# Early-fusion transformer layer, f32, 8 cores: each merging matmul issued as four column tiles of 32

## The chip, the cores and the metric

One Trainium2 chip, all 8 cores. Each core runs the same program on 4 of the 32 images, with a copy of all weights; the cores don't speak to each other. The metric is device time in microseconds of the slowest core.

## The reference, cut to what matters

The kernel computes a patch tokenizer, attention with squared distances (8 heads), and a feed-forward layer whose weights are merged for every image from shared weights and 8 task vectors. The merging is what the change touches:

```python
gh = relu(einsum('bsd,hd->bsh', x, gfc1_w) + gfc1_b)
g = (einsum('bsh,eh->bse', gh, gfc2_w) + gfc2_b).mean(axis=1)   # gates, 8 per image
W1m = W1 + einsum('be,efd->bfd', g, tv_W1)                      # F = 2048, D = 512, E = 8
W2m = W2 + einsum('be,edf->bdf', g, tv_W2)
h = relu(einsum('bsd,bfd->bsf', x, W1m) + b1m[:, None, :])      # S = 273 tokens
out = einsum('bsf,bdf->bsd', h, W2m) + b2m[:, None, :]
```

All of it is in float32; products of large matrices are done as three fp32r products of high and low parts.

## The kernel before, in words

The program has two parts with a barrier between them. `prepare_and_attend` (to about 307 us) does tokens, attention and the sums for the gates. `feed_forward` does the merging and the feed-forward layer, in 16 chunks of 128 hidden units, and for each chunk over the core's 4 images.

Merging on TensorE (`merge`, line 1120). A task vector block is laid out so that the 128 input partitions of a matmul hold 16 rows of weights ("a stripe") for each of 8 task vectors. The moving operand `gates` is [128, 16 x 4]: the gate of a task vector and image on the diagonal of a stripe, built once (line 1364). The stationary operand is a block `tv1[:, k, g, :]` or `tv2[:, g, :]` of [128, 128] f32. One matmul writes [128, 64] f32: for 128 output partitions the 16 merged rows for 4 images. The 8 stripes of one unit `k` fill one PSUM bank, [128, 512]. Chunk 0 has 8 units and all later chunks 6, 98 units in all; the other half of W2 is merged by ScalarE (line 1278, products) and GpSimd (line 1334, sums). Only a unit's last matmul increments `merge_mm`.

What follows a unit: VectorE adds the shared weights into the bank (`add_base`, line 1395, waits for `merge_mm`), ScalarE writes the high part to SBUF (`high_part`, line 1208), VectorE the low part (`low_part`, line 1401). There are two merge banks, so the matmuls of a unit wait for the low part of the unit two before. SyncE loads the next chunk's block into the same buffer after `merge_mm` (`load_tv`).

The products of the layer: `hidden_units` (line 1134, 12 matmuls of 274 moving columns, weights read with a step of 4 elements) and `outputs` (line 1155, 12 matmuls of 274 columns).

The order on TensorE is written out by hand. Chunk 0's 8 units run back to back first. Then for each chunk `c` and image `b`: units of chunk `c + 1` named in BEFORE[b], the hidden units of the next image, units named in AFTER[b], the outputs of this image:

```python
BEFORE, AFTER = ((0,), (2,), (3,), (5,)), ((1,), (), (4,), ())
for k in BEFORE[b] if more else ():
    merge(c + 1, k)
if b + 1 < B:
    hidden_units(c, b + 1)
elif more:
    hidden_units(c + 1, 0)
for k in AFTER[b] if more else ():
    merge(c + 1, k)
outputs(c, b)
```

So each of the 90 later units stands alone between other matmuls. Ahead of chunk 0 come the products for the gates: `gate_products` with four matmuls into 128 output partitions (line 1088, `gfc2_rep`) and one (line 1090, `row_rep`, 1 row), then four into 8 output partitions (line 1088, `gfc2T`) and one (line 1090, `gate_row`), then eight fp32r matmuls of 512 columns (line 1179) and one f32 matmul from 8 rows (line 1096). In the first part, line 418 has f32 matmuls with 2 moving columns, and lines 532 and 533 f32 matmuls of 8 rows with 512 moving columns.

Of the kernel before, what the change touches and what calls it, by code (L numbers as in the profile page):

```python
# [23 lines left out]
P = 128  # L24
# [33 lines left out]
def early_fusion(nc, x, txt, tok_w, tok_b, w_qkv, w_proj, b_proj, gfc1_w, gfc1_b, gfc2_w, gfc2_b,  # L58
# [21 lines left out]
    BEGUN = 1  # L80
    PRODUCTS = 3
    HIDDEN_SLOTS = 3

    h2_dram = nc.dram_tensor("h2_scratch", (B, S, D), F32, kind="Internal").ap()
    x2_dram = nc.dram_tensor("x2_scratch", (B - 2, P, 2, DC, SE), F32, kind="Internal").ap()
# [812 lines left out]
    def feed_forward(scope):  # L898
        def sb(name, shape, dt=F32):
            return scope.enter_context(nc.sbuf_tensor(name, shape, dt))  # L900
# [7 lines left out]
        def stripes(c, k):  # L908

            return range(STRIPES) if k < DC else range((k - DC) * STRIPES, min((k - DC + 1) * STRIPES, W2_STRIPES if c else DC * STRIPES))  # L910

        def first_unit(c):
            return units(0) + (c - 1) * units(1) if c else 0
# [4 lines left out]
        gates = sb("gates", [P, STRIPE, B])  # L918
# [44 lines left out]
        def merge_bank(c, k):  # L963
            return (first_unit(c) + k) % 2 if c else k
# [4 lines left out]
        def hidden_bank(b):  # L969
            return 2 + b % 2  # L970
# [51 lines left out]
        with nc.Block() as block:  # L1022
# [58 lines left out]
            def _(pe):  # L1081
# [22 lines left out]
                def merge(c, k):  # L1104

                    if c == 0 and k == 0:
                        pe.wait_ge(first_ld, 16 * 4)
                        pe.wait_ge(gates_ready, 2)
                    if c:
                        pe.wait_ge(tv_ld[k], 16 * c)  # L1110
                    if c == 0 and k == POOL_GATES_BANK:

                        pe.wait_ge(gates_ready, 4)
                    if c:

                        pe.wait_ge(low, k + 1 if c == 1 and k < 2 else first_unit(c) + k - 1)
                    width = STRIPE * B
                    for n, g in enumerate(stripes(c, k)):
                        lhs = tv1[:, k, g, :] if k < DC else tv2[:, g, :] if g < W2_STRIPES else tv_rest[:, g - W2_STRIPES, :]
                        m = pe.matmul(ps[:, merge_bank(c, k), n * width:(n + 1) * width], lhs,  # L1120
                                      gates[:].rearrange("p f b -> p (f b)"), start=True, stop=True)
                    m.then_inc(merge_mm, 1)

                def hidden_units(c, b):
# [14 lines left out]
                def outputs(c, b):  # L1139
# [4 lines left out]
                    for u in range(2):  # L1144
# [3 lines left out]
                        for k in range(2):  # L1148
# [5 lines left out]
                            for n, (wk, hk) in enumerate(PARTS):  # L1154
                                m = pe.matmul(ps[:, 4 + dc, 0:SE], w2[c % 2][:, wk, b, dc * P:(dc + 1) * P],  # L1155
                                              hid[:, (B * c + b) % HIDDEN_SLOTS, hk, :], start=(n == 0 and c > 0), stop=(n == 2))
                        m.then_inc(ff2_mm, 1)
# [23 lines left out]
                for k in range(units(0)):  # L1181
                    merge(0, k)
                hidden_units(0, 0)
                for c in range(CHUNKS):

                    more = c + 1 < CHUNKS
                    for b in range(B):
# [9 lines that stand above are left out]
                        if not more and b:  # L1197
                            turn_rows(b - 1)
# [3 lines left out]
            def _(act):  # L1202
# [15 lines left out]
                def high_hidden(c, b):  # L1218
                    turn = B * c + b
                    act.wait_ge(relu_done, turn + 1)  # L1220
                    if turn >= HIDDEN_SLOTS:

                        act.wait_ge(ff2_mm, 2 * (turn - HIDDEN_SLOTS) + 2)
                    nc.scalar.copy(hid[:, turn % HIDDEN_SLOTS, 0, :], ps[:, hidden_bank(b), 0:SE]).then_inc(hid_high, 1)  # L1224

# [126 lines left out]
            def _(dve):  # L1352
# [50 lines left out]
                def low_hidden(c, b):  # L1403
                    turn = B * c + b
                    slot = turn % HIDDEN_SLOTS
                    dve.wait_ge(hid_high, turn + 1)
# [151 lines left out]
    ps = whole.enter_context(nc.psum_tensor("ps", [P, 8, 512], F32))  # L1558
# [16 lines left out]
    with ExitStack() as scope:  # L1575
        def placed(name, shape, dt=F32):
            return scope.enter_context(nc.sbuf_tensor(name, shape, dt))
# [5 lines left out]
        sums = [placed(f"sums{k}", [P, B, POOL_D]) for k in range(2)]  # L1583
        hid = placed("hid", [P, HIDDEN_SLOTS, 2, SE], F32R)
        PLACED = STRIPES * D + E * POOL_D + W2_STRIPES * P + 4 * D + 2 * B * POOL_D + HIDDEN_SLOTS * 2 * SE
# [78 lines left out]
```

## Time and profile before

| | us |
|---|---|
| median of 3 runs | 821.12 |
| lowest and highest | 818.88, 822.35 |
| profiled execution, span of the slowest core (core 6) | 816.6 |
| spans of the 8 cores in it | 808.9 to 816.6 |
| granted TensorE clock, mean of the 8 cores | 0.940 to 0.949 |

The span runs from the first to the last instruction of the program on one core; a run's time holds a few us around it. PE is TensorE's matmuls and PEld its weight loads; the ends of matmuls are modelled, and start times are records. A group of matmuls in the order of time therefore ends later than its last start by the length of one record, and the next group may start before that end.

### The profile page before, as it was taken

The numbers are of one execution on the slowest core, as the hardware profiler recorded it, in microseconds if no ns is written. First come the engines' busy times: TensorE is split into PE (matmuls) and PEld (weight loads), VectorE is DVE, ScalarE is ACT, GpSimd is POOL, SyncE is SP. The second block draws the span as 40 slices with busy tenths as digits, with TensorE's granted clock in tenths as the row PEclk, the third lists the DMA queues.
The fourth block names the chain that finished last, engine by engine and source line by source line (L and its number), as shares of the span: only waits on it lengthen the run. The fifth ranks groups of instructions, "written<-read, shape, count | busy, mean of one in ns | idle before, by whom it ended". The sixth has DMA issues, their size and how long they took to land.

```text
span 816.6 us, 13110 instructions; the slowest of 8 cores (808.9 to 816.6 us)
## 1 busy us (share of the span) xinstructions
PE 760.2 (93%) x4736; PEld 704.7 (86%) x4736; DVE 531.8 (65%) x929; ACT 471.7 (58%) x1071; POOL 331.4 (41%) x261
## 2 busy tenths in 40 slices
PE   3788999999999979999999999999999999999990
PEld 2467878878878768999999999999999999999990
DVE  2584764673671533545887787788778878877648
ACT  3445725644655611455766767676767677676443
POOL 0323111210110010265666656566666666566305
PEclk9898999999998975579999999999999999999995
DMA  8600012001007006155535643654465355444103
GB/s 240 201 1 1 1 35 87 1 23 68 1 1 259 1 28 244 56 201 183 188 122 181 199 164 114 219 183 133 152 206 178 130 183 192 166 136 133 54 3 110
DMA packets 25218, 97.54 MB, mean 119 GB/s; under 512 B 3250, under 2 KB 3378, under 8 KB 21826
## 3 DMA queue, kind: packets, MB, share of 16 engines
q1 hardware_dynamic: 25154, 96.71, 35.9%
q8 instruction: 38, 0.62, 0.3%
q14 instruction: 26, 0.21, 0.1%
HBM read 89.98 MB, written 6.72 MB: 118 GB/s over the span
## 4 chain that ended last, share of the span: by engine, by line
PE 59%; DVE 2%; ACT 1%; issue 0%; DVEq 0%
PE ps L1120 23%; PE ps L1134 23%; PE ps L1155 12%; PE ps L1153 1%; PE ps L1179 0%; DVE out_stats L1466 0%; DVE tv_pool L1476 0%; DVE tv L1483 0%; PE ps L1171 0%; ACT sums L1249 0%; DVE products L1490 0%; ACT tv_pool L1237 0%; PE ps L1088 0%; DVE tv L1490 0%; DVE shifts L1461 0%
## 5 line engine op out<-in xcount | busy, mean ns | idle before, releaser
L1334 POOL TENSOR_TENSOR sums<-sums,products 128x512 f32<-128x512 f32 x210 | 269.5, 1302 | 197.1 <-ACT products L1278 189.8
L1120 PE MATMUL ps<-gates,tv 128*128 128x64 f32 x1536 | 194.3, 284 | 0.0
L1120 PEld LDWEIGHTS ps<-gates,tv 128*128 128x128 f32 x1536 | 193.6, 204 | 0.1
L1278 ACT ACTIVATE products<-tv_pool,pool_gates 128x256 f32<-128x256 f32 x420 | 186.6, 501 | 0.3 <-POOL sums L1334 0.3
L1208 ACT CAST w<-ps 128x512 fp32r<-128x512 f32 x98 | 74.4, 759 | 111.0 <-DVE ps L1395 109.3
L1155 PE MATMUL ps<-hid,w 128*128 128x274 f32 x768 | 113.7, 295 | 0.0
L1155 PEld LDWEIGHTS ps<-hid,w 128*128 128x128 f32 x768 | 103.7, 192 | 0.0
L1401 DVE TENSOR_TENSOR w<-ps,w 128x512 fp32r<-128x512 f32 x98 | 80.3, 819 | 34.8 <-ACT w L1208 34.8
L1134 PE MATMUL ps<-x,w 128*128 128x274 f32 x384 | 98.4, 408 | 0.0
L1134 PE MATMUL ps<-xT,w 128*128 128x274 f32 x384 | 98.3, 405 | 0.0
L1134 PEld LDWEIGHTS ps<-xT,w 128*128 128x128 f32 x384 | 92.6, 329 | 0.0
L1134 PEld LDWEIGHTS ps<-x,w 128*128 128x128 f32 x384 | 92.6, 329 | 0.0
L1395 DVE TENSOR_TENSOR ps<-ps,base 128x512 f32<-128x512 f32 x98 | 68.5, 699 | 33.2 <-PE ps L1120 30.7
L1419 DVE TENSOR_TENSOR acc<-ps,acc 128x546 f32<-128x546 f32 x120 | 84.0, 722 | 1.6
L320 POOL TENSOR_TENSOR h<-h,norm_bias 98x512 f32<-98x512 f32 (+1 forms) x12 | 15.0, 1276 | 140.4 <-DVE rows L735 140.4
L1437 DVE SCALAR_TENSOR_TENSOR sums<-tv_pool,pool_gates,base 128x256 f32<-128x256 f32 x60 | 70.9, 1218 | 0.0
L814 DVE RECIPROCAL denoms<-denoms 128x274 f32<-128x274 f32 x16 | 29.9, 1867 | 61.2 <-ACT denoms L601 61.2
L1407 DVE TENSOR_TENSOR hid<-ps,hid 128x274 fp32r<-128x274 f32 x64 | 28.4, 443 | 61.2 <-ACT hid L1224 61.2
L1216 ACT ACTIVATE ps<-ps,biases 128x274 f32<-128x274 f32 x64 | 29.6, 463 | 62.3 <-PE ps L1134 62.2
L586 ACT ACTIVATE probs<-ps,exp_bias,exp_scale 98x274 f32<-98x274 f32 (+1 forms) x96 | 54.9, 580 | 14.9 <-PE ps L439 13.0
L458 PE MATMUL ps<-probs,v 98*128 98x274 f32 (+1 forms) x192 | 60.5, 403 | 3.1 <-DVE denoms L817 3.1
L390 PE MATMUL ps<-tok_wT,patches 128*98 128x512 f32 x144 | 39.7, 436 | 14.0 <-ACT tok_wT L651 12.5
(165 smaller groups left out, 941.8 us busy)
## 6 DMA issues: line engine op xcount, KB each, us to landing
tv<-tv_W SPq DMA_DIRECT2D x90, 512.0 KB, 5.0
tv_pool<-tv_W_pool SPq DMA_DIRECT2D x16, 1024.0 KB, 5.1
base<-shared_W SPq DMA_DIRECT2D x16, 512.0 KB, 4.8
raw_patches<-x SPq DMA_DIRECT2D x4, 588.0 KB, 5.2
x_scratch<-xT SPq DMA_DIRECT2D x2, 1096.0 KB, 6.0
x<-x_scratch SPq DMA_DIRECT2D x2, 1096.0 KB, 11.1
v<-w_qkv SPq DMA_DIRECT2D x2, 1024.0 KB, 14.4
tv<-tv_W SPq DMA_DIRECT2D x1, 2048.0 KB, 11.2
```

The lines of the kernel that those rows point to most:

```text
L458: m = pe.matmul(ps[:, PV_BANKS[hd % 3], 0:SE], v[p][0:n, s, hd, :], probs[0:n, hd % PROBS, s, :], start=(s == 0), stop=(s == NT - 1))
L586: nc.scalar.activation(probs[0:n, hd % PROBS, s, :], ps[0:n, k % 2, 0:SE], ACT.Exp, bias=exp_bias[p][0:n, s, hd:hd + 1], scale=exp_scale[p ...
L1120: m = pe.matmul(ps[:, merge_bank(c, k), n * width:(n + 1) * width], lhs, gates[:].rearrange("p f b -> p (f b)"), start=True, stop=True)
L1134: m = pe.matmul(ps[:, hidden_bank(b), 0:SE], w1[c % 2][:, wk, dc, :, b], x2[b][:, xk, dc, :], start=(n == 0), stop=(n == 3 * DC - 1))
L1155: m = pe.matmul(ps[:, 4 + dc, 0:SE], w2[c % 2][:, wk, b, dc * P:(dc + 1) * P], hid[:, (B * c + b) % HIDDEN_SLOTS, hk, :], start=(n == 0 an ...
L1208: nc.scalar.copy(merged(c, k, 0), in_bank(c, k)).then_inc(high, 1)
L1278: nc.scalar.activation(products[:, n // 2 % PRODUCTS, k], tv_pool[tc % 2][:, e], ACT.Copy, scale=pool_gates[:, 2 * pair + k, e:e + 1]).the ...
L1334: nc.gpsimd.tensor_tensor(total, total, products[:, m % PRODUCTS], ALU.add).then_inc(pooled, 1)
L1395: dve.tensor_tensor(in_bank(c, k), in_bank(c, k), shared.unsqueeze(2).to_broadcast([P, shared.shape[1], B]), ALU.add).then_inc(based, 1)
L1401: dve.tensor_tensor(merged(c, k, 1), in_bank(c, k), merged(c, k, 0).bitcast(F32), ALU.subtract).then_inc(low, 1)
L1419: dve.tensor_tensor(acc[:, b, 2 * u:2 * u + 2, :], ps[:, output_banks(u), 0:S], before, ALU.add).then_inc(added, 1)
L1437: dve.scalar_tensor_tensor(total, tv_pool[c % 2][:, e], pool_gates[:, b, e:e + 1], total if e else base[c % 2][:, 1, W2_D:], ALU.mult, ALU ...
```

## The change

Each matmul of `merge` becomes four. Matmul number `at` takes 32 of the 128 columns of the stationary operand, the whole moving operand, and writes 32 of the 128 output partitions of the same bank and columns. The increment of `merge_mm` sits on the last of the four of the last stripe. Nothing else differs.

```diff
--- before.py
+++ after.py
@@ -80,6 +80,7 @@
     BEGUN = 1
     PRODUCTS = 3
     HIDDEN_SLOTS = 3
+    COLUMNS = 32
 
     h2_dram = nc.dram_tensor("h2_scratch", (B, S, D), F32, kind="Internal").ap()
     x2_dram = nc.dram_tensor("x2_scratch", (B - 2, P, 2, DC, SE), F32, kind="Internal").ap()
@@ -1117,8 +1118,10 @@
                     width = STRIPE * B
                     for n, g in enumerate(stripes(c, k)):
                         lhs = tv1[:, k, g, :] if k < DC else tv2[:, g, :] if g < W2_STRIPES else tv_rest[:, g - W2_STRIPES, :]
-                        m = pe.matmul(ps[:, merge_bank(c, k), n * width:(n + 1) * width], lhs,
-                                      gates[:].rearrange("p f b -> p (f b)"), start=True, stop=True)
+                        for at in range(0, P, COLUMNS):
+                            m = pe.matmul(ps[at:at + COLUMNS, merge_bank(c, k), n * width:(n + 1) * width],
+                                          lhs[:, at:at + COLUMNS], gates[:].rearrange("p f b -> p (f b)"),
+                                          start=True, stop=True)
                     m.then_inc(merge_mm, 1)
 
                 def hidden_units(c, b):
```

## Rows read from the trace of the kernel before

**Rows 1.** The page: busy us (share of the span), instructions.

```profile
PE 760.2 (93%) x4736; PEld 704.7 (86%) x4736; DVE 531.8 (65%) x929; ACT 471.7 (58%) x1071; POOL 331.4 (41%) x261
```

**Rows 2.** The page: the chain that ended last, by line.

```profile
PE ps L1120 23%; PE ps L1134 23%; PE ps L1155 12%; PE ps L1153 1%; PE ps L1179 0%; DVE out_stats L1466 0%; DVE tv_pool L1476 0%; DVE tv L1483 0%; PE ps L1171 0%; ACT sums L1249 0%; DVE products L1490 0%; ACT tv_pool L1237 0%; PE ps L1088 0%; DVE tv L1490 0%; DVE shifts L1461 0%
```

**Rows 3.** By stretch: length, busy PE, PEld, DVE, ACT, POOL, clock, DMA share, GB/s.

```profile
308.00:356.00 48.00, 48.00 (x222) 46.61 (x222) 19.04 (x32) 17.36 (x35) 11.18 (x9) 0.50 0.53 192
356.00:440.00 84.00, 84.00 (x577) 84.00 (x577) 60.74 (x91) 55.71 (x129) 51.33 (x41) 1.00 0.49 164
...
520.00:600.00 80.00, 80.00 (x552) 80.00 (x550) 62.94 (x92) 55.66 (x131) 51.28 (x40) 1.00 0.49 164
```

**Rows 4.** The page: costliest groups of instructions of the feed-forward part.

```profile
L1120 PE MATMUL ps<-gates,tv 128*128 128x64 f32 x1536 | 194.3, 284 | 0.0
...
L1208 ACT CAST w<-ps 128x512 fp32r<-128x512 f32 x98 | 74.4, 759 | 111.0 <-DVE ps L1395 109.3
...
L1401 DVE TENSOR_TENSOR w<-ps,w 128x512 fp32r<-128x512 f32 x98 | 80.3, 819 | 34.8 <-ACT w L1208 34.8
...
L1395 DVE TENSOR_TENSOR ps<-ps,base 128x512 f32<-128x512 f32 x98 | 68.5, 699 | 33.2 <-PE ps L1120 30.7
```

**Rows 5.** TensorE in order of time, 396 to 412 us: start, length, group, count.

```profile
396.29 3.07 PE L1134 MATMUL ps<-xT,w 128*128 128x274 f32 x12
399.19 1.89 PE L1120 MATMUL ps<-gates,tv 128*128 128x64 f32 x16
400.90 1.78 PE L1155 MATMUL ps<-hid,w 128*128 128x274 f32 x12
402.51 1.90 PE L1120 MATMUL ps<-gates,tv 128*128 128x64 f32 x16
```

**Rows 6.** The chain in order of time: start, length, what, count.

```profile
313.80 27.50 PE ps L1120 x128
...
344.23 3.31 PE ps L1120 x16
```

**Rows 7.** TensorE in order of time, from the second part's first matmul.

```profile
307.46 1.14 PE L1088 MATMUL ps<-gate_sums_all,gfc_rep 128*128 128x4 f32 x8 [1.44 <-PEq L99]
308.54 0.58 PE L1090 MATMUL ps<-n_tokens,row_rep 1*128 1x4 f32 x2
309.05 0.35 PE L1088 MATMUL ps<-gate_sums_all,gfc2T 128*8 128x4 f32 x8
309.33 0.20 PE L1090 MATMUL ps<-n_tokens,gate_row 1*8 1x4 f32 x2
309.46 3.78 PE L1179 MATMUL ps<-ident_r 128*128 128x512 f32 x8
```

**Rows 8.** Line 1088 by itself: duration min/median/max, first and last start.

```profile
L1088 PE MATMUL ps<-gate_sums_all,gfc_rep x8: 244/253/356, 307.5 to 308.3; 128*128 128x4 f32 x8
...
L1088 PE MATMUL ps<-gate_sums_all,gfc2T x8: 168/168/175, 309.1 to 309.2; 128*8 128x4 f32 x8
```

**Rows 9.** TensorE, two windows below 0.2 us long in one merging unit.

```profile
399.19 0.22 PE L1120 MATMUL ps<-gates,tv 128*128 128x64 f32 x1
...
399.25 0.61 PE L1120 MATMUL ps<-gates,tv 128*128 128x64 f32 x4
```

**Rows 10.** TensorE from 26 to 29 us, and line 533's durations by itself.

```profile
27.52 1.09 PE L533 MATMUL ps<-squared,ones 8*128 8x512 f32 x2
...
L533 PE MATMUL ps<-squared,ones x2: 587/622/657, 27.5 to 27.9; 8*128 8x512 f32 x2
```

**Rows 11.** Line 1179 by itself: duration min/median/max, first and last start.

```profile
L1179 PE MATMUL ps<-ident_r x8: 628/628/792, 309.5 to 312.6; 128*128 128x512 f32 x8
```

**Rows 12.** The page: DMA queues, packets, MB, share of 16 engines.

```profile
q8 instruction: 38, 0.62, 0.3%
```

**Rows 13.** Line 1155 alone in two stretches: length, busy PE and PEld, granted clock, DMA share, GB/s.

```profile
308.00:356.00 48.00, 1.62 (x6) 1.58 (x6) 0.50 0.53 192
356.00:440.00 84.00, 21.67 (x139) 18.98 (x138) 1.00 0.49 164
```

## The prediction

> **What bounds the kernel now.** I read the busy shares first [rows 1]: TensorE is busy 93% of the span, VectorE 65%, ScalarE 58%, GpSimd 41%. Then the chain that ended last [rows 2]: three lines of TensorE are 58% of the span, and line 1120, the merging matmul that the change touches, is 23%. Then the stretches of the feed-forward part [rows 3]: from 308 us on TensorE is busy in every microsecond of a stretch, the others in at most 63 of 80. So from 308 to 770 us a nanosecond more or less on TensorE is one on the end. The group table [rows 4] gives line 1120 194.3 us for 1536 records (16 matmuls of chunk 0 read another buffer and are a group of their own).
>
> **What one merging matmul costs now.** The code makes 98 units (8 for chunk 0, 6 for each of 15 others) of 8 matmuls, 784 in all, 768 of them in that group; 1536 records are two per matmul: an f32 product is two pairs of weight load and matmul. In the order of time [rows 5] a unit's 16 pairs take 1.71 us from their first start to the next group's first (399.19 to 400.90): 214 ns a matmul. At half clock the 128 pairs of chunk 0 took 27.50 us and the first of two units that came next 3.31 us [rows 6]: 430 and 414 ns.
>
> What sets this pitch? Each matmul moves 64 columns through a load of 128. Three neighbours separate the terms. (1) Load of 128 columns, 4 moving: line 1088's first group ran 1.14 us for 8 pairs, the last record lasting 356 ns [rows 7, 8], so (1140 - 356) / 7 = 112 ns a pair; with only 4 columns to move, this is the load. 112 x 15 is also the 1.71 us of a merging unit: the merges are bound by loads. (2) Load of 8 columns, 4 moving: (350 - 168) / 7 = 26 ns a pair [rows 7, 8], with little to load or move; I call this the floor of a start. The clock stood at half [rows 3], so at full clock it is this or less. (3) The moving part alone: a unit's first two matmuls, whose loads were early, start at 399.19 and 399.25 [rows 9], and 512 moving columns in f32 took 1.09 - 0.657 = 0.43 us from start to start of line 533's pair [rows 10], 54 ns for 64. I take 56 ns. For a load of 32 columns I scale between (1) and (2): 112 / 128 is 0.88 ns a column, 28 ns, and with a small fixed part 30.
>
> **The change.** Every merging matmul becomes four, one for each quarter of the output partitions, each of two pairs: 8 pairs instead of 2, a load of 32 columns and the same 64 moving columns each. The sum of loaded columns stays (8 x 32 for 2 x 128); the moving work is four times as much, and only pays if quarters run beside each other. No DMA, wait, operand or semaphore moves; the increment sits on the last quarter, and VectorE's add of the base waits for the same event as before, with 2.3 us of work behind it per unit (699 + 759 + 819 ns, [rows 4]) that hid under the TensorE work of the next stages and hides better if that is longer.
>
> Sequence for one matmul: quarter A first pass, A second pass, B first pass, and so on. The two passes of one quarter use the same columns of the array, so the second starts 56 ns after the first. The next quarter uses other columns and can start as soon as the engine can start anything: 26 ns. So 82 ns a quarter and 4 x 82 = 328 ns a matmul. The loads fit in between (60 of 82 ns). No row has two quarters beside each other, so the bounds: below, 26 ns for every start (208 ns); above, no quarter beside another, 56 ns each (448 ns). Between them I take 328, as it is built from two measured steps and wants nothing new but neighbouring columns working together.
>
> The Trainium skill, *TensorE: Matmul & The Clock Gate*, section "Part 3: Packing small matmuls — row/col tiling", says that tiles on different columns do run together, about 4 ns apart in their starts. By that rule a quarter would cost 60 ns, as the two loads then take as long, and a matmul 240; it is the second rival below.
>
> Sum at full clock: a unit goes from 1.71 to 8 x 0.328 = 2.62 us, +0.91 us. 88 of the 98 units are there (chunk 0 and two more are at half clock): +80 us. At half clock 56 ns is 112, the floor stays 26: 4 x 138 = 552 for 430 ns, +0.12 us for 80 matmuls: +10 us.
>
> **Changes of shape.** The engine now goes from full loads to quarters and back around every unit. Lines 1088 and 1090 pass through four shapes in turn [rows 7]: first group start 307.46 plus 7 x 0.112 is a last start at 308.25, the next group starts at 308.54, 0.29 us later where a pair at half clock takes 0.215; 0.51 us for the next two for 0.43; 0.28 for eight at 26 ns (0.21); 0.13 for two (0.05). Each is 0.07 to 0.08 us over. Then line 1179's first full load isn't hidden: 792 for 628 ns [rows 11], 0.16 us. Two changes and one such load are 0.31 us, at half clock; half of that if all of it scales. I take 0.2 us. Chunk 0's 8 units follow one another, so there are 91 blocks: +18 us (14 to 28). The Trainium skill, *TensorEngine Tiling (Array Packing)*, section "Key Properties", says that a change of tiling mode drains TensorE; the rows agree, at the 0.07 us above.
>
> **Costed at nothing.** 9408 more TensorE instructions: its instruction queue moved 0.62 MB in 38 packets at 0.3% of 16 engines' time [rows 12], some 1.0 us a packet. Twice as many, one each 5 us in a merge, is hidden unless packets wait behind the transfers; with that cover gone, 38 x 1 us is the worst. The other engines have over 15 us in 80 free [rows 3].
>
> Sum: 80 + 10 + 18 = +108 us on the profiled 816.6. The profiled execution's own span is 816.6 and the median of three times 821.12, so 4.5 us lie around it; I add to the median: **929 us**.
>
> **Rivals.** (a) *Every start costs 26 ns and nothing else*, because each quarter queues its own two passes: 208 for 214 ns at full clock (-4 us over 88 units), 208 for 430 at half clock (-18 us over 80 matmuls), +14 for the changes of shape: -8, or 813 us; with changes hidden, 799. For it: the pitch now is all load, and loads of four quarters might run side by side. Against: the second pass would start before the first has moved its 64 columns. It decides at 22 / 91 = 0.24 us of switching a block: below that the kernel is faster than before. (b) *Starts of different quarters nearly coincide*: the loads, 8 x 30 = 240 ns, become the bound. 1.92 for 1.71 us: +18; half clock 448 for 430: +1; +18: 858 us. For it: loads sum to the same columns as now. Against: 26 ns is the shortest start in the trace. (c) *The quarters don't run beside each other*, or the program's tiles aren't taken as such: 8 x 56 = 448 ns, 3.58 for 1.71 us: +165; half clock 896 for 430: +37; +18: 1041 us. For it: nothing in the trace shows two matmuls streaming together; all starts are in order. (d) *The clock doesn't hold.* From 308 to 356 us TensorE was busy throughout and still at 0.50 [rows 3]; merges were nearly all that it did. With longer merges of narrow loads it might fall between the dense stretches: a merge at 552 ns for 328 is 1.8 us a unit, +158 us; line 1155 took 1.62 us for 6 at half clock and 21.67 for 139 at full [rows 13], so +0.11 us each for 768, +85: up to 1170 us.
>
> **How the numbers follow.** My forecast 0.40, (a) 0.10, (b) 0.24, (c) 0.20, (d) 0.06. With its own unknowns (26 or 30 ns a start, 0.15 to 0.31 us a block) the forecast spans 915 to 950. The range for 8 in 10 takes (b), the forecast and (c): 828 to 1050, leaving out most of (a), (d) and the upper edge of (c). About 0.5%, 4 us, can be told from no change: slower by more 0.90, within 0.03, faster 0.07, all of the last from (a) with switching below 0.2 us a block.
>
> **What would show it.** In the changed profile line 1120 has 6272 records of 32 columns; a unit has 64, and its length from first start to the next group's is 2.8 us by my forecast, 1.8 by (a), 2.1 by (b), 3.8 by (c). Pairs of starts 56 and 26 ns apart show the two steps by themselves. The gap from a unit's last start to the next group's shows the change of shape. Lines 1134 and 1155 should keep their 2.90 and 1.61 us [rows 5]; the granted clock should stay 1.00 from 356 us. I am wrong if the two passes of a quarter start under 50 ns apart, if quarters start 56 apart, or if TensorE begins to idle at a wait in the feed-forward part.

## The result, and the profile after

The changed kernel takes 761.4 us (median of 4 runs, 760.69 to 761.96), the kernel before 820.2 us beside it: a ratio of 0.928, with a 95% interval of 0.926 to 0.930. The forecast was 929 us, with a range of 828 to 1050.

The page of the changed kernel: span, busy time of TensorE, the chain by line, TensorE's instruction queue. Line 1122 is the merging matmul now, 1137 the hidden units (1134 before), 1158 the outputs (1155 before).

```profile
span 760.2 us, 22518 instructions; the slowest of 8 cores (749.5 to 760.2 us)
...
PE 692.5 (91%) x9440; PEld 612.8 (81%) x9440; DVE 516.3 (68%) x929; ACT 470.6 (62%) x1071; POOL 336.1 (44%) x261
...
q8 instruction: 75, 1.23, 0.7%
...
PE ps L1137 25%; PE ps L1122 14%; PE ps L1158 13%; PE ps L1156 1%; PE ps L1182 0%; DVE out_stats L1469 0%; DVE tv_pool L1479 0%; DVE tv L1486 0%; PE ps L1174 0%; ACT sums L1252 0%; DVE products L1493 0%; ACT tv_pool L1240 0%; PE ps L1089 0%; DVE tv L1493 0%; DVE shifts L1464 0%
```

Line 1122 has fallen to 14% of the span, from 23% [rows 2]; TensorE has twice the records and is still busy for 91%.

The group table; after the bar busy us and mean ns, then idle time ahead of the group.

```profile
L1122 PE MATMUL ps<-gates,tv 128*32 128x64 f32 x6144 | 107.8, 223 | 8.3 <-issue 8.3
L1158 PE MATMUL ps<-hid,w 128*128 128x274 f32 x768 | 113.6, 294 | 0.0
```

The stretches (length, then busy time and count of PE, PEld, DVE, ACT and POOL, granted clock, DMA share, GB/s), which answer to [rows 3]:

```profile
308.00:338.00 30.00, 20.28 (x551) 17.65 (x550) 14.49 (x32) 8.33 (x14) 3.77 (x3) 0.72 0.51 167
338.00:356.00 18.00, 16.95 (x296) 15.94 (x299) 9.76 (x17) 14.05 (x34) 12.39 (x10) 1.00 0.79 264
356.00:730.00 374.00, 373.06 (x7026) 352.10 (x7015) 303.07 (x469) 284.96 (x664) 258.12 (x198) 1.00 0.54 178
```

TensorE is still busy in nearly every microsecond from 356 us on, so the time was saved on TensorE itself. It comes to the full clock at 338 us here, where it stood at half until 356 before.

TensorE in order of time, the same place as in [rows 5]:

```profile
395.87 3.09 PE L1137 MATMUL ps<-x,w 128*128 128x274 f32 x12
398.90 1.10 PE L1122 MATMUL ps<-gates,tv 128*32 128x64 f32 x64
399.93 1.81 PE L1158 MATMUL ps<-hid,w 128*128 128x274 f32 x12
401.66 1.10 PE L1122 MATMUL ps<-gates,tv 128*32 128x64 f32 x64
```

A merging unit has 64 pairs, as forecast, but lasts 399.93 - 398.90 = 1.03 us: 16 ns a pair, 129 ns a matmul, where it was 1.71 us and 214 ns. The groups ahead of a unit are longer by 0.12 to 0.13 us (3.03 for 2.90, 1.73 for 1.61); I put this down to the change of shape.

How the 64 starts lie, by three windows that end later and later (start of the group, length, count of matmuls begun by the window's end):

```profile
398.90 0.26 PE L1122 MATMUL ps<-gates,tv 128*32 128x64 f32 x4
...
398.90 0.32 PE L1122 MATMUL ps<-gates,tv 128*32 128x64 f32 x8
...
398.90 0.38 PE L1122 MATMUL ps<-gates,tv 128*32 128x64 f32 x12
```

Four matmuls have begun 0.06 us after the first start, eight after 0.13 and twelve after 0.16. The records have them 6 and 7 ns apart within a four, the second four 80 ns after the first, and the fours 55 to 56 ns apart from then on.

Chunk 0, in the same view, with what ended the idle time in brackets:

```profile
312.14 3.78 PE L1182 MATMUL ps<-ident_r 128*128 128x512 f32 x8
...
316.42 3.34 PE L1122 MATMUL ps<-gates,tv 128*32 128x64 f32 x180
324.29 3.51 PE L1122 MATMUL ps<-gates,tv 128*32 128x64 f32 x128 [4.53 <-issue]
330.49 1.52 PE L1122 MATMUL ps<-gates,tv 128*32 128x64 f32 x74 [2.69 <-issue]
331.70 0.33 PE L1122 MATMUL ps<-gates,tv_pool 128*32 128x64 f32 x2
331.79 0.33 PE L1122 MATMUL ps<-gates,tv 128*32 128x64 f32 x2
331.81 1.61 PE L1122 MATMUL ps<-gates,tv_pool 128*32 128x64 f32 x50
334.49 2.35 PE L1122 MATMUL ps<-gates,tv_pool 128*32 128x64 f32 x76 [1.07 <-issue]
336.77 3.10 PE L1137 MATMUL ps<-x,w 128*128 128x274 f32 x12
```

It lasts 336.77 - 316.42 = 20.35 us for 27.5 before [rows 6], although TensorE pauses in it for 8.3 us, each time at "issue", which means that nothing the profile knows was waited for.

The difference of the two spans, 816.6 - 760.2 = 56.4 us, adds up from these rows: 88 units by 0.68 us are -60, the two units that stood at half clock before (3.31 us [rows 6], now 1.03) are -5, chunk 0 is -7, the groups ahead of 90 units by some 0.12 us are +11, and the second part begins later (line 1182 at 312.14, line 1179 at 309.46 before [rows 7]), +2.7. That is -58, some 2 us more than the difference, which is within what the groups vary.

### The profile page after: what moved, and what is told of

It is laid out like the page before. It is cut to its first block, busy times and chain, and to the rows that moved or that the text cites. A ratio compares the mean times of both kernels' runs of the same rounds, so it can differ in the third digit from the quotient of the medians.

```text
span 760.2 us, 22518 instructions; the slowest of 8 cores (749.5 to 760.2 us)
## 1 busy us (share of the span) xinstructions
PE 692.5 (91%) x9440; PEld 612.8 (81%) x9440; DVE 516.3 (68%) x929; ACT 470.6 (62%) x1071; POOL 336.1 (44%) x261
## 3 DMA queue, kind: packets, MB, share of 16 engines
q8 instruction: 75, 1.23, 0.7%
## 4 chain that ended last, share of the span: by engine, by line
PE 54%; DVE 2%; issue 2%; ACT 1%; DVEq 0%
PE ps L1137 25%; PE ps L1122 14%; PE ps L1158 13%; PE ps L1156 1%; PE ps L1182 0%; DVE out_stats L1469 0%; DVE tv_pool L1479 0%; DVE tv L1486 0%; PE ps L1174 0%; ACT sums L1252 0%; DVE products L1493 0%; ACT tv_pool L1240 0%; PE ps L1089 0%; DVE tv L1493 0%; DVE shifts L1464 0%
## 5 line engine op out<-in xcount | busy, mean ns | idle before, releaser
L1337 POOL TENSOR_TENSOR sums<-sums,products 128x512 f32<-128x512 f32 x210 | 274.3, 1328 | 134.7 <-ACT products L1281 129.6
L1122 PE MATMUL ps<-gates,tv 128*32 128x64 f32 x6144 | 107.8, 223 | 8.3 <-issue 8.3
L1122 PEld LDWEIGHTS ps<-gates,tv 128*32 128x32 f32 x6144 | 92.5, 112 | 22.2 <-issue 16.2
L1440 DVE SCALAR_TENSOR_TENSOR sums<-tv_pool,pool_gates,base 128x256 f32<-128x256 f32 x60 | 63.5, 1094 | 2.4 <-DMA base<-shared_W 2.4
```

The source lines that it names most:

```text
L1122: m = pe.matmul(ps[at:at + COLUMNS, merge_bank(c, k), n * width:(n + 1) * width], lhs[:, at:at + COLUMNS], gates[:].rearrange("p f b -> p ...
L1337: nc.gpsimd.tensor_tensor(total, total, products[:, m % PRODUCTS], ALU.add).then_inc(pooled, 1)
L1440: dve.scalar_tensor_tensor(total, tv_pool[c % 2][:, e], pool_gates[:, b, e:e + 1], total if e else base[c % 2][:, 1, W2_D:], ALU.mult, ALU ...
```

## The experiments

All are variants of the changed kernel, unless it is said otherwise, and their times stand beside 819 to 820 us of the kernel before.

### Column tiles of 64

```diff
-    COLUMNS = 32
+    COLUMNS = 64
```

> Column tiles of 64: half the pairs, 32 in a unit. Theory (each column tile has its own queue, loads and streams of different tiles run side by side, so a matmul costs its two passes of 64 columns, 2 x 56 ns, whatever the number of tiles, as long as a tile's load takes no longer than that): a unit's length from first start to the next group's stays at 1.03 to 1.10 us, and with half the instructions the pauses of 4.5, 2.7 and 1.1 us in chunk 0 shrink or go: 752 to 758 us. Rival (narrow loads are cheap by themselves and the engine is paced by starts, some 14 ns a pair, with loads one after another): 4 loads of 64 columns at 56 ns are 224 ns, the unit is back at 1.8 us, time 820 to 840 us.

757.0 us (755.5 to 757.9), ratio 0.923 (0.921 to 0.926). In order of time, a unit and what follows; below, TensorE's waits (us in total, times, longest):

```profile
397.94 1.15 PE L1122 MATMUL ps<-gates,tv 128*64 128x64 f32 x32
399.02 3.10 PE L1137 MATMUL ps<-xT,w 128*128 128x274 f32 x12
```

```profile
PE ps L1122 <- issue: 2.2, 1, 2.2
```

32 pairs in 399.02 - 397.94 = 1.08 us. With the loads of the tiles in a row (224 ns a matmul) it would be 1.8. So a tile's load of 64 columns fits beside the other tile's load and nearly under the 56 ns of moving (in the records a tile starts a pair every 58 ns here), and the number of tiles hardly matters. The pauses shrink to 2.2 us. The theory's numbers held.

### Quarter outermost

```diff
-for n, g in enumerate(stripes(c, k)):
-    ...
-    for at in range(0, P, COLUMNS):
+for at in range(0, P, COLUMNS):
+    for n, g in enumerate(stripes(c, k)):
```

> The same 64 pairs of a unit, but quarter outermost: 16 pairs in a row go to the same quarter. Theory (tiles have queues of their own, but the engine takes instructions in order and looks only a few ahead): neighbours in the program must be different quarters, so here it is 56 ns a pair, a unit of 3.6 us, about 2.5 us more for 98 units: near 1000 us. Rival (a deep look-ahead, or pacing by starts alone): unit stays near 1.0 us and the time near 761.

950.1 us in one run: the same instructions in another order cost 189 us more than the changed kernel. A unit and the next group:

```profile
402.81 3.18 PE L1122 MATMUL ps<-gates,tv 128*32 128x64 f32 x64
405.92 3.09 PE L1137 MATMUL ps<-xT,w 128*128 128x274 f32 x12
```

3.11 us for 64 pairs. The starts of that unit, by windows that end later:

```profile
402.81 0.75 PE L1122 MATMUL ps<-gates,tv 128*32 128x64 f32 x10
...
402.81 0.86 PE L1122 MATMUL ps<-gates,tv 128*32 128x64 f32 x12
...
402.81 1.11 PE L1122 MATMUL ps<-gates,tv 128*32 128x64 f32 x20
```

The windows end at 403.35, 403.45 and 403.75 us. Ten starts in the first 0.54 us are one each 56 ns (the first step is 80). After the twelfth they come faster, 8 in 0.30 us: in the records the second quarter begins 6 ns after the thirteenth start, with three pairs of the first left. That made 49 ns on the average where 56 was expected, and 950 us where it was near 1000. It settles two steps: two matmuls of one quarter never begin less than 55 ns apart, and matmuls of different quarters run beside each other. So the four that begin within 21 ns in the changed kernel are of four quarters. (The records don't name the quarter, but they last 243 ns in place of 219, as only the first of each quarter does here.) This is so although the program has the second pass of a quarter ahead of the first pass of the next. TensorE doesn't start matmuls of different column tiles in program order.

### How many pairs it looks past

The stripes two (or four) at a time, the quarter outside of them, so that 4 (or 8) pairs in a row go to one quarter; for four, `i:i + 4` and a step of 4:

```diff
-for n, g in enumerate(stripes(c, k)):
-    ...
-    for at in range(0, P, COLUMNS):
+pairs = [[(n, g) for n, g in enumerate(stripes(c, k))][i:i + 2] for i in range(0, len(stripes(c, k)), 2)]
+for at, n, g in [(at, n, g) for pair in pairs for at in range(0, P, COLUMNS) for n, g in pair]:
```

> Stripes two at a time, quarter outside of them: four pairs in a row go to one quarter. With sixteen in a row the second quarter began when the first had four pairs left. Theory (a quarter's queue holds four pairs, and the engine goes on past them to the next quarter): four in a row still all run beside each other, a unit of 1.03 to 1.06 us, time 759 to 764 us. Rival (the engine looks over a window of some eight pairs, whatever their quarter): two quarters at a time, 28 ns a pair, a unit of 1.8 us, time 825 to 835 us.

> Stripes four at a time: eight pairs in a row go to one quarter. Theory (queue of four): the next quarter begins when the one before has started four, so two run at a time, 28 ns a pair on the average; a unit of 1.75 to 1.95 us, 98 units lose 0.8 us each, 830 to 845 us. Rival (the queue is deeper than eight): unit stays 1.03 us, time 761. Rival (window of eight pairs in all): one quarter at a time, 56 ns a pair, as with sixteen in a row, 950 us.

Two stripes, core 3:

```profile
401.52 1.17 PE L1123 MATMUL ps<-gates,tv 128*32 128x64 f32 x64
402.62 1.83 PE L1159 MATMUL ps<-hid,w 128*128 128x274 f32 x12
```

The first four starts of that unit, by windows that end at 401.54 and 401.57 us:

```profile
401.52 0.26 PE L1123 MATMUL ps<-gates,tv 128*32 128x64 f32 x2
...
401.52 0.28 PE L1123 MATMUL ps<-gates,tv 128*32 128x64 f32 x4
```

Four stripes:

```profile
402.09 2.41 PE L1123 MATMUL ps<-gates,tv 128*32 128x64 f32 x64
404.43 3.11 PE L1138 MATMUL ps<-x,w 128*128 128x274 f32 x12
```

The start of that unit, by windows that end at 402.340 and 402.345 us:

```profile
402.09 0.47 PE L1123 MATMUL ps<-gates,tv 128*32 128x64 f32 x5
...
402.09 0.50 PE L1123 MATMUL ps<-gates,tv 128*32 128x64 f32 x6
```

Two stripes: 402.62 - 401.52 = 1.10 us a unit, nearly as with one, and not the 1.8 of a window over all pairs. The run's 777.0 us is not a price of it: cores 4 and 5 had a clock of 0.92 and set that time, while the other six had spans of 756 to 764. Four stripes: 2.34 us a unit and 877.4 us. The order of the four values (1.03, 1.10, 2.34 and 3.11 us for 2, 4, 8 and 16 pairs in a row) is that of a queue of about four pairs for each quarter, which the next quarter's pairs can pass.

The first four starts say the same in another way. With two pairs in a row to a quarter they lie 6 to 7 ns apart, with four in a row 13 to 14 ns. So the next quarter comes later by some 3.3 ns for each pair that stands ahead of it in the program, as if pairs were handed out in program order at that pace and each tile started its own when it can.

The price of the eight was missed, 2.34 for 1.75 to 1.95 us and 877 for 830 to 845. The starts in the records show why. A quarter's second start comes 80 ns after its first, the three after it 56 ns apart, and the next quarter joins 6 ns after the fifth, when three pairs are left (five starts by 402.340 us, six by 402.345). That is 80 + 3 x 56 + 6 = 254 ns for 8 pairs and not 4 x 56 = 224. Why the first step is longer, and whether it is a queue in the engine or a limit on loads ahead, stays open.

### Half the moving columns

```diff
+rows = STRIPE // 2 if c else STRIPE
-m = pe.matmul(ps[at:at + COLUMNS, merge_bank(c, k), n * width:(n + 1) * width],
-              lhs[:, at:at + COLUMNS], gates[:].rearrange("p f b -> p (f b)"),
+m = pe.matmul(ps[at:at + COLUMNS, merge_bank(c, k), n * width:n * width + rows * B],
+              lhs[:, at:at + COLUMNS], gates[:, 0:rows].rearrange("p f b -> p (f b)"),
```

From chunk 1 on half of the merged rows are not computed.

> From chunk 1 on each quarter moves 32 instead of 64 columns (half of the merged rows are not computed); chunk 0 merges in full. Theory (bound by the moving columns of each tile): 8 pairs take about 56 to 60 ns instead of 112, a unit 0.5 to 0.6 us instead of 1.03, 90 units save 35 to 45 us, 715 to 730 us. Rival (paced by loads or by starts): unit stays at 1.0 us, time within 3 us of 761.

748.6 us, where 715 to 730 was expected. The unit, and TensorE's waits:

```profile
401.82 0.76 PE L1123 MATMUL ps<-gates,tv 128*32 128x32 f32 x64
402.52 3.10 PE L1138 MATMUL ps<-xT,w 128*128 128x274 f32 x12
```

```profile
PE ps L1123 <- issue: 13.4, 8, 4.4
PE ps L1123 <- DVE w L1405: 6.2, 9, 1.0
```

A unit does fall, to 0.70 us, so quarters are bound by what they move; 0.5 to 0.6 was expected, and in the records a quarter starts a pair every 32 ns or so, not every 28. 90 x 0.33 = 30 us were gained, but the time falls by 13 us only. The merges wait 13.4 us at issue where the changed kernel waits 9.3, and 6.2 us for the low parts that free their bank (line 1405), which it doesn't wait for at all. That is 10 us given back. Another part is the clock: it stood at half for 3.4 us at 437.7 and again at 584.5 us, where the changed kernel kept 1.00. Some 4 us are not placed. The theory holds for what sets the pitch; the time was forecast without the next limits.

The same cut on the kernel before, with full matmuls:

```diff
+rows = STRIPE // 2 if c else STRIPE
-m = pe.matmul(ps[:, merge_bank(c, k), n * width:(n + 1) * width], lhs,
-              gates[:].rearrange("p f b -> p (f b)"), start=True, stop=True)
+m = pe.matmul(ps[:, merge_bank(c, k), n * width:n * width + rows * B], lhs,
+              gates[:, 0:rows].rearrange("p f b -> p (f b)"), start=True, stop=True)
```

Here too half of the merged rows are missing from chunk 1 on.

> The kernel before, full matmuls, but from chunk 1 on each moves 32 instead of 64 columns (half of the merged rows are not computed). Theory (full matmuls are paced by their loads of 128 columns): a unit stays at 1.70 us, time within 3 us of the kernel before; with quarters the same cut took a unit from 1.03 to 0.69 us. Rival (a pair's 112 ns is load and stream in turn): 27 ns less a pair, a unit of 1.3 us, 36 us faster.

A unit at full clock, and the stretches (length, busy PE, PEld, DVE, ACT, POOL, granted clock, DMA share, GB/s):

```profile
440.88 1.86 PE L1121 MATMUL ps<-gates,tv 128*128 128x32 f32 x16
442.58 1.79 PE L1156 MATMUL ps<-hid,w 128*128 128x274 f32 x12
```

```profile
356.00:440.00 84.00, 84.00 (x486) 84.00 (x485) 48.96 (x77) 46.35 (x109) 42.92 (x34) 0.80 0.38 122
...
421.10:434.80 13.70, 13.70 (x63) 13.70 (x63) 7.06 (x11) 5.26 (x13) 5.84 (x5) 0.50 0.21 67
...
440.00:520.00 80.00, 80.00 (x503) 80.00 (x503) 55.69 (x81) 51.05 (x118) 46.41 (x37) 0.87 0.52 168
...
600.00:680.00 80.00, 80.00 (x533) 80.00 (x532) 61.23 (x89) 54.99 (x128) 50.11 (x39) 0.97 0.49 154
```

442.58 - 440.88 = 1.70 us, the same as with 64 columns: full matmuls are bound by their loads, and the moving columns were hidden. But the time is 852.9 us, 34 us *more* for less work. The granted clock shows where it went: 0.80 and 0.87 in stretches that stood at 1.00 [rows 3]. It fell to half (1.2 GHz) again and again, as from 421.1 to 434.8 us, while TensorE was busy in every microsecond. All eight cores show it: their clock was 0.89 to 0.92 from 356 to 700 us, 1.00 in the kernel before. Quarters with 32 moving columns nearly kept their clock (0.95 to 0.96 over the span). That was not expected by either theory, and it is one run.

### Chunk 0 with full matmuls

```diff
-for at in range(0, P, COLUMNS):
+columns = COLUMNS if c else P
+for at in range(0, P, columns):
```

> Chunk 0 with full matmuls as before, quarters after it. Chunk 0 took 27.5 us before and 20.4 us with quarters, 8.3 us of that in pauses at issue. Theory (the pauses are code that has not arrived, quarters still win there): 7 us slower than the changed kernel, 767 to 769 us. Rival (the change's pauses cost as much as it gives in chunk 0, or shift the clock): within 2 us of 761.

771.4 us (ratio 0.941, 0.939 to 0.943), where 767 to 769 was expected: 10 us slower than the changed kernel. The two profiled spans differ by 8.6 us: chunk 0 takes 7.0 us more, and the second part begins 1.6 us later. Quarters win in chunk 0 with their pauses. A part of the 7 us can be the clock, which stood at 0.50 from 313 to 350 us in this run and came to full in between in the changed kernel.

Together with the tiles of 64 this bears on the pauses of the changed kernel:

```profile
PE ps L1122 <- issue: 9.3, 4, 4.5
```

9.3 us with 64 pairs a unit, 8.3 of them in chunk 0; 2.2 with 32; none in the merges with 16. They grow with the rate at which TensorE takes instructions.

The trace shows what they are. The instruction queue moved 75 packets and 1.23 MB (38 and 0.62 MB before [rows 12]), so 16.4 KB a packet; 9440 pairs are 18880 instructions, 252 for each packet, or some 128 pairs. And TensorE ran just 128 pairs between two pauses: x128, then 74 + 2 + 2 + 50. A packet came in each of the three pauses or just ahead of it. In the first pause, from 319.76 to 324.29 us, the DMA view of 319.8 to 322.0 us has no packet of that queue, nor has that of 323.0 to 324.29, and between them it has one:

```profile
q8 instruction: 1, 0.02, 6.0%
```

TensorE went on 1.3 us after this packet had landed. By the records, the merges of the changed kernel have 23 pauses over 0.9 us on its eight cores, and each ends 1.3 to 1.5 us after a packet of this queue has landed. So the pauses are code that is not there yet. Why a packet doesn't come earlier stays open.

### Fewer changes of shape

```diff
-BEFORE, AFTER = ((0,), (2,), (3,), (5,)), ((1,), (), (4,), ())
+BEFORE, AFTER = ((0, 1), (2,), (3, 4), (5,)), ((), (), (), ())
```

> Quarters, with units 0 and 1 and units 3 and 4 of a chunk one behind the other: 60 blocks of merges instead of 90, so 30 fewer changes between full matmuls and quarters and back. The trace of the changed kernel shows 221 for 129 ns into a unit after line 1155's matmuls, 325 for 237 after line 1134's, and 149 for 84 ns out of it. Theory (each change costs that): 30 x (0.09 + 0.065 us) is 4.7 us, up to 7 with the first full load exposed: 754 to 757 us, unless the bank of the second unit isn't free. Rival (the order matters more: the second unit of a pair waits for its bank, or code arrives too late): 760 us or above.

> The kernel before in the same paired order, full matmuls: a control. Theory: there is no change of shape, so the order is worth nothing: within 2 us of the kernel before. Rival (the order itself helps or harms by waits): differs by as much as the pair with quarters does.

Quarters: 754.4 us (752.5 to 756.3), 7 us less than the changed kernel. Full matmuls: 825.7 us, ratio 1.006 (1.003 to 1.009), outside the 2 us that were expected, so the order by itself gains nothing. That it costs something isn't shown: in six of the eight runs below 830 us two neighbouring cores had a clock of 0.91 to 0.92 and set the time (in three of twelve of the kernel before), while the other cores stayed below 820 us, as before.

A double unit and the next group:

```profile
402.17 1.99 PE L1122 MATMUL ps<-gates,tv 128*32 128x64 f32 x128
404.10 3.09 PE L1137 MATMUL ps<-xT,w 128*128 128x274 f32 x12
```

1.93 us for two where two single ones are 2.06. But 128 pairs in a row run out of instructions more often, also behind chunk 0:

```profile
PE ps L1122 <- issue: 13.6, 10, 4.7
```

That is 4.3 us more than in the changed kernel. Then both gains together, tiles of 64 in the paired order:

> Column tiles of 64 and the paired order together. Theory (the two gains are independent: halves keep the unit at 1.08 us and spare the pauses at issue, pairing spares 30 changes of shape): 757.0 less 5 to 7 us, 749 to 752 us. Rival (the pairing gained by filling pauses that halves don't have): 755 us or above.

```profile
402.56 1.15 PE L1122 MATMUL ps<-gates,tv 128*64 128x64 f32 x32
403.65 3.09 PE L1137 MATMUL ps<-x,w 128*128 128x274 f32 x12
...
408.20 2.08 PE L1122 MATMUL ps<-gates,tv 128*64 128x64 f32 x64
410.22 3.10 PE L1137 MATMUL ps<-x,w 128*128 128x274 f32 x12
```

**745.8 us** (744.9 to 746.7), ratio 0.911 (0.910 to 0.913): the fastest version here, below the expected 749. Pairing gave 11 us over the single tiles of 64, 0.37 us for each block that is gone, and not 0.16 to 0.23; with quarters it is 11 us too, once the 4.3 us of further pauses are added to the 7. A double unit gives 2 x 1.09 - 2.02 = 0.16 us of it; the rest is in the groups around, which are shorter where no unit follows (in the records 2.93 for 3.02 us in line 1137 and 1.62 for 1.72 in line 1158).

## Why the prediction was wrong, step by step

**The bound, right.** TensorE set the time from 308 to 770 us, and the merges were paced by loads of 128 columns: cutting their moving columns in half left 1.70 us a unit.

**56 ns of moving for a pass, right.** It is what paces the merges now: 4 quarters, two passes each, 112 ns a matmul, and 16 x 56 = 896 ns of the 1.03 us of a unit.

**"The two passes of one quarter ... the second starts 56 ns after the first. The next quarter ... 26 ns", wrong: the step that failed.** The first half holds. The second took for granted that the next quarter has to stay behind the second pass, as it does in the program. It doesn't: the first passes of four quarters begin 7 ns apart, and their second passes follow together. 4 x (56 + 26) = 328 ns became 2 x 56 + some 17 for the ends of a unit = 129. Quarter outermost shows what in-order waiting costs where it exists.

**The floor of a start, 26 ns, wrong for this use.** It came from eight pairs that all go to the same eight columns [rows 7]. It is the distance within one tile; between tiles 6 to 7 ns were measured, and the step is 3.3 ns for each pair of the program between them.

**Loads of quarters one after another, wrong.** 8 x 30 = 240 ns was taken as a bound in rival (b). A unit of 0.70 us with 32 moving columns leaves under 11 ns for each of 64 loads, so loads of different quarters run beside each other as well, unless a load of 32 columns costs under 11 ns by itself; 28 was the estimate, and no run has such loads alone. The other bound from below, 208 ns in (a), was eight starts of 26 ns and fell with that floor. With this, no bound of the sum lay below 208 ns, and the true value was 129.

**Rival (a) had the mechanism and the wrong price.** "Each quarter queues its own two passes" is what the runs show. It was given 0.10 and priced by the 26 ns floor, so it stood at -8 us and not at -60; its reading for the kernel, that loads of four quarters might run side by side, was the one to follow. The Trainium skill, *TensorE: Matmul & The Clock Gate*, "Part 3: Packing small matmuls — row/col tiling", says that column tiles run together, about 4 ns apart, which the trace bears out with 3.3 ns a pair, 6 to 7 between quarters of two pairs each; it also says that matmuls start in program order, and this the trace contradicts across column tiles. The 240 ns drawn from it had that order in it, and the loads in a row.

**Changes of shape, nearly right.** 0.2 us a block were forecast. Against full matmuls the groups ahead of a unit grew by 0.12 us, and in the records the way from a unit's last start to the next group's first grew from 84 to 149 ns, 0.065: 0.185 us, +17 us for +18. That the size came out so near is partly luck, as the 0.2 was a choice between 0.15 and 0.31. Pairing says that taking a block away gives more than this difference, 0.37 us.

**Code costed at nothing, wrong.** 9.3 us of pauses at issue in the merges, 8.3 of them in chunk 0, where no other matmuls lie between units. The forecast had 38 us as the worst and zero as likely. It reckoned with one packet each 5 us in a merge; at 16 ns a pair the 128 pairs of a packet last 2.1 us, and packets came 3.9 to 6.2 us apart.

**Clock, not foreseen on this side.** Rival (d) had it falling; it came to full 18 us earlier, 338 for 356, and chunk 0 ran partly at full clock (0.72 over 308 to 338 us for 0.50). So the two units behind chunk 0 gave 2.3 us each and not 0.68.

## What to carry to other kernels

Ask of an f32 matmul with few moving columns whether its load or its stream sets the pitch: cutting the moving columns tells it, and where it is the load, column tiles win although they move four times as much, since loads and streams of different tiles run side by side. Put neighbours in different tiles, take the widest tile whose load still hides, or nearly hides, under its stream (64 columns here, which also halves the instructions), and group tiled matmuls, as each way in and out costs some 0.2 to 0.4 us. A floor measured within one unit of hardware is no floor across several: where no row has the parallel case, the bound from below has to be work divided by the number of units.

## What the runs showed of the hardware that was not expected

- Column tiles pass each other: in program order A, A, B, B, C, C, D, D the starts come as four within 21 ns, then the next four, 80 ns after in a unit's first step and 56 ns after in all later ones. It holds for 2 and 4 pairs in a row to one tile, and breaks at 8 (37 ns a pair) and 16 (49 ns).
- Less work, slower kernel: with full matmuls of 32 moving columns TensorE was busy throughout, and the granted clock fell from 1.00 to 0.80 to 0.97 by stretch, +34 us in one run, on all eight cores.
- TensorE can run out of instructions: with 64 pairs in a microsecond it ran the 128 pairs of one instruction packet and then paused up to 4.5 us, until 1.3 to 1.5 us after the next packet had landed.
